# Scores of two images in one product over block-diagonal keys

**Profile.** One profiled execution on the slowest core, in us unless ns is written; L12 is line 12 of the kernel. 1 busy time (PEld: TensorE's weight loads), 2 busy tenths in 40 slices (PEclk: granted clock), 3 DMA queues, 4 the chain that ended last, 5 costly groups with the idle time before them and its releaser, 6 DMA issues.

```text
span 561.6 us, 10169 instructions; the slowest of 8 cores (558.0 to 561.6 us)
## 1 busy us (share of the span) xinstructions
PE 509.4 (91%) x3396; PEld 478.5 (85%) x3396; DVE 339.5 (60%) x923; ACT 311.6 (55%) x692; POOL 317.7 (57%) x404
## 2 busy tenths in 40 slices
PE   2489998888888988899999999999999999999991
PEld 1368777777777777799999999999999999999991
DVE  3676988888899846415445545366365655645324
ACT  1355888888888845454454445444554445554540
POOL 0896788888766601255465365464653646446450
PEclk9999999999999969899999999999999999999996
DMA  8052443333221131301002002012020110000000
GB/s 200 25 131 75 103 87 99 86 88 98 73 56 36 32 101 23 108 0 30 0 2 83 0 1 83 0 32 53 1 83 1 33 42 2 26 2 25 1 26 21
DMA packets 19092, 27.64 MB, mean 49 GB/s; under 512 B 2046, under 2 KB 11390, under 8 KB 19040
## 3 DMA queue, kind: packets, MB, share of 16 engines
q1 hardware_dynamic: 19040, 26.99, 18.3%
HBM read 16.48 MB, written 6.89 MB: 42 GB/s over the span
## 4 chain that ended last, share of the span: by engine, by line
PE 66%; POOL 17%; DVE 6%; issue 3%; DMA 3%; ACT 2%; SPq 1%; DVEq 0%; POOLq 0%; ACTq 0%
PE bank L557 25%; PE bank L570 25%; POOL tap L987 5%; POOL conv_pool L995 5%; POOL conv_pool L990 4%; PE bank L510 4%; PE bank L414 3%; PE bank L533 2%; PE bank L450 2%; POOL conv_pool L987 1%; DMA wv<-in_wqkv 1%; PE bank L480 1%; PE bank L536 1%; DVE nscore L816 1%; PE bank L463 1%
## 5 line engine op out<-in xcount | busy, mean ns | idle before, releaser
L1030 POOL TENSOR_TENSOR h_lo<-x_in,h_hi 128x392 fp32r<-128x392 f32 (+2 forms) x144 | 148.3, 1030 | 146.5 <-ACT x_in L704 142.1
L701 ACT ACTIVATE h_hi<-bank,vecs 128x392 fp32r<-128x392 f32 (+2 forms) x144 | 80.4, 558 | 163.8 <-PE bank L557 163.6
L557 PE MATMUL bank<-z_hi,w1h 128*128 128x392 f32 (+2 forms) x288 | 95.7, 332 | 3.6 <-DVE z_lo L921 3.5
L557 PE MATMUL bank<-z_lo,w1h 128*128 128x392 f32 (+2 forms) x288 | 94.1, 327 | 0.0
L557 PE MATMUL bank<-z_hi,w1l 128*128 128x392 f32 (+2 forms) x288 | 94.0, 326 | 0.0
L570 PE MATMUL bank<-h_hi,w2l 128*128 128x392 f32 (+2 forms) x288 | 93.5, 325 | 0.0
L570 PE MATMUL bank<-h_lo,w2h 128*128 128x392 f32 (+2 forms) x288 | 93.5, 325 | 0.0
L570 PE MATMUL bank<-h_hi,w2h 128*128 128x392 f32 (+2 forms) x288 | 93.5, 325 | 0.0
L704 ACT ACTIVATE x_in<-bank,vecs 128x392 f32<-128x392 f32 (+2 forms) x144 | 79.3, 551 | 0.0
L480 PE MATMUL bank<-vt,probt 98*98 98x98 f32 x576 | 66.5, 262 | 0.0
L480 PEld LDWEIGHTS bank<-vt,probt 98*98 98x98 f32 x576 | 60.4, 179 | 0.0
(11 more groups left out here) (105 smaller groups left out, 900.7 us busy)
## 6 DMA issues: line engine op xcount, KB each, us to landing
x_in<-in_xa SPq DMA_DIRECT2D x12, 294.0 KB, 4.8
relu_d<-relu SPq DMA_DIRECT2D x24, 147.0 KB, 3.8
proj_in<-relu_d SPq DMA_DIRECT2D x9, 392.0 KB, 4.6
q_stack<-q_hi SPq DMA_DIRECT2D x24, 98.0 KB, 2.0
y<-in_xr SPq DMA_DIRECT2D x4, 392.0 KB, 5.5
out<-r SPq DMA_DIRECT2D x4, 392.0 KB, 2.7
y<-in_xr SPq DMA_DIRECT2D x4, 336.0 KB, 4.9
out<-r SPq DMA_DIRECT2D x4, 336.0 KB, 2.3
```

Of the source, the lines that this page charges most:

```text
L557: mm = pe.matmul(hid[f % 2][:, 0:T], w[:, k, f * P:(f + 1) * P], x[:, k, :], start=n == 0, stop=n == 3 * KT - 1)
L701: act.activation(h_hi[:, b % HRING, 0:T], hid[f % 2][:, 0:T], ACT.Gelu, bias=col("b1", f)).then_inc(a_g, 1)
L1030: pool.tensor_tensor(h_lo[:, b % HRING, 0:T], h_f[b % 3][:, 0:T], h_hi[:, b % HRING, 0:T].bitcast(F32), ALU.subtract).then_inc(g_hl, 1)
```

**Starting point.**

| what | us |
|---|---|
| time, median of 3 runs (lowest to highest) | 563.76 (562.88 to 565.09) |
| time of the profiled execution | 563.36 |
| its span (slowest core) | 561.6 |
| TensorE busy in the span | 509.4 |
| VectorE busy | 339.5 |
| ScalarE busy | 311.6 |
| GpSimd busy | 317.7 |
| in 130 to 160 us, a stretch of the turns: TensorE, VectorE, ScalarE, GpSimd busy | 26.77, 26.41, 24.96, 23.87 of 30 |

**Task.**

```python
for i in range(NH):
    if i > 0:
        feat = feat + chunks[i]
    qkv = _conv1x1(feat, Wqkv[i], bqkv[i])
    q, k, v = jnp.split(qkv, [KEY_DIM, 2 * KEY_DIM], axis=1)
    q = depthwise_5x5(q, Wdw[i]) + bdw[i]
    attn = jnp.einsum('bcn,bcm->bnm', q, k) * SCALE + bias[i]
    attn = jax.nn.softmax(attn, axis=-1)
    feat = jnp.einsum('bdm,bnm->bdn', v, attn)
    feats.append(feat)
src2 = conv1x1(relu(concat(feats)), Wproj) + bproj
x = layernorm(src + src2)
out = layernorm(x + fc2(gelu(fc1(x))))
```

**Patch.** The keys of a turn go to one tile, `k_all`, and two DMAs copy them from there into a block-diagonal tile of which there are two copies: image 0's keys into the first 196 columns of partitions 0 to 63, image 1's keys into the last 196 columns of partitions 64 to 127, the rest zero. A unit is now half the queries of both images in one window, and its scores are one product with 128 contracted rows and 392 columns. The order of the transposes, of the attended output and of the bias follows from that. GpSimd zeroes the blocks at the start. `h_lo` shares its room with the blocks, and its first write waits for the last scores. GpSimd's own tap products become tensor-tensor multiplications with the factor broadcast.

```diff
-        k_stack = [sb(f"k_stack{b}", [P, GROUP, N], F32R) for b in range(2)]
+        k_all = sb("k_all", [P, GROUP, N], F32R)
+        k_room = sb("k_room", [P, 4 * GROUP * N], F32R)
+        k_blocks = [k_room[:, 2 * GROUP * N * b:2 * GROUP * N * (b + 1)].rearrange("p (h a n) -> p h a n", h=2, a=GROUP)
+                    for b in range(2)]
...
-        h_lo = sb("h_lo", [P, HRING, TM], F32R)
+        h_lo = k_room[:, 0:HRING * TM].rearrange("p (a b) -> p a b", a=HRING)
...
+            def block_k(t):
+                if t.t >= 2:
+                    await_(p_s, t.units0 - UPT)
+                else:
+                    await_(g_set, 2)
+                await_(v_ks, t.chunks0 + CHUNKS)
+                for h in range(2):
+                    rows = slice(64 * h, 64 * h + 64)
+                    sp.dma_start(k_blocks[t.t % 2][rows, h, :, :].bitcast(F32), k_all[rows, :, :].bitcast(F32)).then_inc(s_kst, 16)
...
             for t in ALL_TURNS:
+                block_k(t)
                 stack_q(t)
...
             def scores(unit):
-                p, h = u // 2, u % 2
+                p, half = u // 2, u % 2
                 if u == 0:
                     pe.wait_ge(s_qst, (t.t + 1) * 16 * PARTS)
-                    pe.wait_ge(v_ks, t.chunks0 + CHUNKS)
+                    pe.wait_ge(s_kst, (t.t + 1) * 32)
...
-                a = 64 * h
-                for m in range(2):
-                    mm = pe.matmul(sc[0:HALF, N * m:N * m + N], q_stack[t.t % 2][a:a + 64, p, HALF * m:HALF * m + HALF],
-                                   k_stack[t.t % 2][a:a + 64, p, :], start=True, stop=True)
-                mm.then_inc(p_s, 1)
+                pe.matmul(sc[0:HALF, 0:2 * N], q_stack[t.t % 2][:, p, HALF * half:HALF * half + HALF],
+                          k_blocks[t.t % 2][:, :, p, :], start=True, stop=True).then_inc(p_s, 1)
...
+                if n == 0 and t.t >= 1:
+                    act.wait_ge(s_kst, t.t * 32)
+                ks = k_all[:, 2 * n:2 * n + w, :].rearrange("p a b -> p (a b)")
...
-                dve.tensor_tensor(attended[pair % 2][:, :].rearrange("p (n h c) -> p h n c", n=2, h=2),
-                                  mix_t[pair % 2][:, :, 0:D].rearrange("p (h n) c -> p h n c", h=2),
-                                  rsums[pair % 2][:, :].rearrange("p (h n) -> p h n", h=2).unsqueeze(3).broadcast_to([HALF, 2, 2, D]),
-                                  ALU.mult).then_inc(v_n, 1)
+                dve.tensor_tensor(attended[pair % 2][:, :].rearrange("p (a c) -> p a c", a=4), mix_t[pair % 2][:, :, 0:D],
+                                  rsums[pair % 2][:, :].unsqueeze(2).broadcast_to([HALF, 4, D]), ALU.mult).then_inc(v_n, 1)
...
+            for b in range(2):
+                pool.memset(k_blocks[b].rearrange("p h a n -> p (h a n)").bitcast(F32), 0.0).then_inc(g_set, 1)
...
-                        pool.tensor_scalar(win(out[:, :]), tap_of(k), w, None, ALU.mult).then_inc(g_conv, 1)
+                        pool.tensor_tensor(win(out[:, :]), tap_of(k), w.unsqueeze(2).broadcast_to([P, WR, WR]), ALU.mult).then_inc(g_conv, 1)
...
+                        if b == 0:
+                            pool.wait_ge(p_s, UNITS)
```

More of the change, by code:

```diff
@@ L249, in build @@
         g_split_hi, g_split = sem("weights_hi_done"), sem("weights_split")
-        s_set, s_setv = sem("memsets_done"), sem("vector_consts_done")
+        s_set, g_set, s_setv = sem("memsets_done"), sem("k_blocks_zeroed"), sem("vector_consts_done")
         s_xa = [sem(f"x_loaded{g}") for g in range(GROUPS)]
@@ L253, in build @@
         s_pin = [sem(f"proj_input_loaded{b}") for b in range(2)]
-        s_qst, s_out = sem("q_stacked"), sem("out_stored")
+        s_qst, s_kst, s_out = sem("q_stacked"), sem("k_blocked"), sem("out_stored")
         s_rf = [sem(f"relu_stored{b}") for b in range(2)]
@@ L460, in transposes @@
                     pe.wait_ge(a_pt, unit - 1)
-                for m in range(2):
+                for h in range(2):
                     for n in range(2):
-                        mm = pe.transpose(tr[unit % 2][0:HALF, N * m + HALF * n:N * m + HALF * (n + 1)],
-                                          prob[unit % 2][:, n, HALF * m:HALF * (m + 1)], ident[0:HALF, 0:HALF])
+                        a = N * h + HALF * n
+                        mm = pe.transpose(tr[unit % 2][0:HALF, a:a + HALF], prob[unit % 2][:, h, HALF * n:HALF * (n + 1)],
+                                          ident[0:HALF, 0:HALF])
                 mm.then_inc(p_t, 1)
@@ L469, in attend @@
                 t, u = unit_of(unit)
-                p, h, pair = u // 2, u % 2, unit // 2
+                p, half, pair = u // 2, u % 2, unit // 2
                 if u == 0:
                     pe.wait_ge(a_v, t.chunks0 + CHUNKS)
-                if h == 0 and pair >= 2:
+                if half == 0 and pair >= 2:
                     pe.wait_ge(a_r, pair - 1)
                 pe.wait_ge(a_pt, unit + 1)
[L477 to L481, removed]
+                for h in range(2):
+                    for n in range(2):
+                        to, v = MIX_T + DV * (2 * half + h), DV * (4 * p + 2 * n + h)
+                        mm = pe.matmul(mix[pair % 2][0:HALF, to:to + MOVED], probt[unit % 2][:, h, HALF * n:HALF * (n + 1)],
+                                       v_flat[t.t % 3][:, v:v + MOVED], start=n == 0, stop=n == 1)
                 mm.then_inc(p_o, 1)
@@ L645, in copy_k @@
                     act.wait_ge(s_setv, 2)
-                ks = k_stack[t.t % 2][:, 2 * n:2 * n + w, :].rearrange("p a b -> p (a b)")
+                if n == 0 and t.t >= 1:
+                    act.wait_ge(s_kst, t.t * 32)
+                ks = k_all[:, 2 * n:2 * n + w, :].rearrange("p a b -> p (a b)")
                 act.activation(ks, kb[:, 0:w * N], ACT.Identity, bias=bk_lo[:, t.head:t.head + 1],
@@ L814, in scores_read @@
                 dve.sem_inc(v_gate, 1)
-                for m in range(2):
-                    ins = dve.tensor_tensor_reduce(nscore[b][:, m, :], sc[0:HALF, N * m:N * m + N], nbias[:, t.head, m, :],
-                                                   1.0, BIG, ALU.add, ALU.min, nmax[b][:, m:m + 1])
+                for h in range(2):
+                    ins = dve.tensor_tensor_reduce(nscore[b][:, h, :], sc[0:HALF, N * h:N * h + N], nbias[:, t.head, u % 2, :],
+                                                   1.0, BIG, ALU.add, ALU.min, nmax[b][:, h:h + 1])
                 ins.then_inc(v_s, 1)
```

**After the run.** The kernel now needs 2.5% less time.

| what | before | changed |
|---|---|---|
| time, median (lowest to highest), us | 563.38 (562.88 to 565.09, 4 runs) | 551.03 (549.88 to 581.96, 4 runs) |
| time of the profiled execution | 563.36 | 549.88 |
| its span, slowest core | 561.6 | 548.1 |
| span, median of the eight cores | 560.6 | 546.3 |

The change made the kernel faster: ratio 0.9752, 95% interval 0.9704 to 0.98.

A forecast was written before the change was run, and what follows sets the result against it. The prediction took the attention turns to be paced by a GpSimd, VectorE, TensorE loop, with only VectorE's wait for GpSimd's sum recoverable: 563.8 - 7 + about 0.5 for the start = 557.3 us, range 553.0 to 564.0.

The forecast's parts named there:

- VectorE's one wait a turn for GpSimd's sum: Attention turns: cheaper GpSimd taps give back VectorE's wait of 0.64 us a turn, 7 us over eleven turns.
- the 600 assumed: GpSimd's five tap products a turn: each falls from 779 to 600 ns, saving 0.9 us a turn.
- The feared cost of the 14-by-14 window: GpSimd taps: if the window causes the 779 ns, taps take 0.95 us, adding 9 us, about 573 us; slower 0.16.
- bring little: TensorE's scores: same columns streamed, one weight load a unit fewer, waits for VectorE's maximum unchanged; no term in the sum.
- almost no idle time in a turn: VectorE in an attention turn: almost everything besides the 0.64 us wait for GpSimd's sum is back to back.
- 0.5 us for the start: Start of the kernel: the change adds about 0.5 us there.
- The key copies cost no wait: Two added transfers a turn: keys land before the stacked q, as the last key split starts 3.2 us before q's low part.

The follow-up runs named there:

- shorter filling: The kernel before plus ten constant TensorE products (196 columns, 128 rows) in TensorE's idle time before the first scores; ratio 1.0001 (0.9975 to 1.0027).
- longer filling: The kernel before plus constant TensorE products: ten before the first scores, nine after the second unit's scores, three after each of the next three units; ratio 0.9998.

**Why the prediction was wrong.**

**Outcome.** The prediction was 557.3 us with a range of 553 to 564; the kernel took 551.03 us instead of 563.38. The direction held; the gain forecast, 6.5 us, was half of the gain that came. Two causes make up the gain. GpSimd's cheaper tap products (a tap is one product of the convolution over q) took 6.9 us off the turns of the attention when put into the old kernel alone. Score products that contract 128 rows instead of 64 took 5.0 us off when put in alone, and the time to 556.64 us; this is the cause that the prediction lacked. A turn is one group of three windows in one head, counted here from GpSimd's first tap in it to that of the next turn, so that the twelve turns give eleven such stretches; a steady turn is the usual one from the third on, and a unit is one of the six parts of a turn that each have scores, transposes and attended products of their own.

**The taps: right in sum, partly by luck.** The prediction said that VectorE's one wait a turn for GpSimd's sum, 0.64 us, would be given back by cheaper tap products, 7 us over eleven turns. With the new taps alone in the old kernel the eleven turns shortened by 6.9 us, from 168.4 to 161.5. The parts differ: the tap fell from 779 to 537 ns instead of the 600 assumed, a steady turn gained 0.5 us, the second turn nothing, and the first turn, paced by GpSimd itself, 1.4. The feared cost of the 14-by-14 window did not appear: the tensor-tensor product reads the same window, and takes 537 ns.

**The scores: the step that failed.** The prediction counted columns and weight loads, said that the scores "bring little", and gave them no term in its sum. It overlooked that the product now contracts 128 rows instead of 64. Put into the old kernel with the block-diagonal keys that it needs, and with the two products a unit and the old taps left as they were, the 128 rows took the time to 556.64 us, a ratio of 0.988 (0.9839 to 0.992), and the eleven turns from 168.4 to 163.4 us. Together with the taps this is the whole gain of the turns: 6.9 + 5.0 = 11.9 us from the two parts alone, 11.6 measured for the change. One product in place of two brought 0.03 us a turn, and the regrouped units nothing.

**The wait that was missed.** The prediction also held that VectorE has almost no idle time in a turn besides its wait for GpSimd's sum, so that this wait was all there was to give back. In the kernel before, VectorE waited longer for ScalarE's q, 6.1 us in eight turns or 0.76 us a turn. With the new taps alone this stayed at 6.2 us; with 128 rows alone it fell to 4.7 us, 0.59 us a turn.

**How the rows act.** Two ways, both in the rows of the runs. First, in every steady turn 0.17 us: after 64-row score products the weight load of the next, 128-row product waited until 0.35 us after the scores began, after 128-row ones until 0.18 us, and that next product is the q product for which ScalarE and VectorE wait. The Trainium skill, TensorEngine Tiling (Array Packing), section Key Properties, says that changing the tiling mode drains TensorE; the late load agrees.

Second, in the second turn 3.2 us (18.40 to 15.16). In six of the old kernel's eight cores TensorE ran nearly all of that turn at its low clock (1.2 GHz), and from 6 us into it TensorE was alone on the chain of work that ended last; the eight attended products of a unit (those of the probabilities with v) took 1.54 us, and the first at 0.86 us began between 45 and 54 us, depending on the core. With 128 rows alone they began between 37 and 46 us. The Trainium skill, TensorE: Matmul & The Clock Gate, section What's actually happening, calls the low clock the default, which activity releases; filling TensorE's idle time with constant 128-row products did raise it, from 0.61 at 24 to 28 us to 1.00 after 28. With a shorter filling it fell again, and then stayed at 0.50 from 36 to 48 us although TensorE's records, 64-row scores among them, cover all of that time.

The rows shorten this turn at an unchanged clock too: where the attended products took 1.54 us in both kernels, a unit took 2.73 us with 64 rows and 2.32 us with 128, and the stretch from the turn's fourth score product to the next q product 6.96 and 5.94 us, 1.0 us less. That the low clock makes the turn longer besides rests on four things: the chain holds TensorE alone there; its products take up to 1.9 times as long; two cores of the old kernel whose granted clock was 0.68 to 0.74 between 32 and 40 us took 17.5 and 17.8 us for the turn instead of 18.4 to 18.6; and with 64 rows and the clock held up by the filling it took 17.0 us despite the added work. How the 3.2 us divide between the two was not measured. Whether the clock rises late because only 64 rows work, or because of the late loads after the 64-row products, was not separated.

**The ends.** The prediction added 0.5 us for the start; no such cost shows, as the first tap came at 14.0 us in the median instead of 14.5. Outside the eleven turns the median span fell by 2.7 us, about 2.4 of it after the last turn's first tap (377.5 to 375.1). Part of that may be the last turn's own work, which has the same products, and part scatter: with the shorter and the longer filling, which change nothing there, this stretch read 377.2 and 376.0 us. It was not taken apart. The key copies cost no wait, as predicted: they land at least 0.9 us before the last part of q in every turn.

**What to carry to other kernels.**

When a product changes the rows it contracts, do not price it by columns alone: look at when the weights of the next product of another height are loaded, and at how long the old kernel stayed at the low clock after its start. Before you say that one wait is all an engine can give back, list all its waits. Here padding 64 rows with zeros to 128 made the kernel 1.2% faster, with twice the multiplications in the scores. Read the first turns of a pipeline apart from the steady ones; a mean per turn taken from the steady stretch hid a turn of 18.4 us beside turns of 15.

**What the runs showed of the hardware.**

- On GpSimd a tensor-scalar with a per-partition factor takes 779 ns for 196 elements, a tensor-tensor with the same factor broadcast 537 ns, and a tensor-tensor over two full tensors 601 ns.
- TensorE's records can cover 4.00 of 4 us, three stretches in a row, while the granted clock stays at 0.50, with 64-row score products in the stream; the stretch before, in which it fell, had 2.20 of 4 us busy. With 128 rows alone in the old kernel, one core has one such stretch, 36 to 40 us.
- After a pair of 64-row products the weight load of a 128-row product began 0.35 us after the pair began, after a 128-row pair 0.18 us. At the low clock a unit of the scores, with the same attended products of 1.54 us, took 2.73 us with 64 rows and 2.32 us with 128.
- The granted clock can miss in a profile: on the slowest core before it reads 1.00 at 36 to 52 us while the attended products take 1.54 us. Durations of one product form decide.
